# Adding the causal mask on TensorE instead of in VectorE's maxima, in a windowed attention stage

## The chip, the cores and the metric

The kernel runs on one core of one Trainium2 chip. The metric is the device time of the whole program in microseconds (us).

## The reference

Input x is 4 sequences of 1024 tokens with 256 features. It is normalised; a causal attention (16 heads of 16) and a two-layer transformer run side by side on the result, and the output is x + s * silu(f). The change touches only the local attention of the transformer, which runs once in each of two layers:

```python
qkv = h @ wqkv                       # 256 -> 3 x 512, 8 heads of 64
q = l2norm(q) * qs;  k = l2norm(k) * ksc
q, k = rotary_xpos(q, k)
# blocks of 128 queries see their own block of keys and the one before it
sim = einsum('bhwid,bhwjd->bhwij', bq * 8, bk)      # 128 x 256 per head and block
mask = (i < j) | (i > j + 128) | (j == -1)
sim = where(mask, -finfo.max, sim)
out = einsum(softmax(sim), bv);  x = x + out @ wo
```

## The kernel before

Everything is cut into 32 tiles of 128 tokens. `phase_window` handles the local attention of a layer, one tile w per step; five engines run their own instruction streams and meet at semaphores. Every engine but VectorE writes the steps as a loop of 4-step bodies (7 rounds) and 4 steps after it; VectorE's loop has bodies of 8 steps (3 rounds) and 8 after it.

What one step does, with the names in the code:

- TensorE (PE): `project` of tile w+2 (L1097, 18 products of 512 columns, into banks 1 to 3 of pX); `attend` of tile w: `turn_p` transposes the probabilities pn in four chunks into banks 0, 1, 3, 0 (L1106), `turn_k` and `turn_q` transpose the normalised q and k of tile w+1 (L1152, L1160) into banks 1 and 3, `values` multiplies with v (L1119); `turn_h` (L1075); `score` of tile w+1 in two halves of four heads (L1184) into pS, which has four PSUM banks, two heads in each; `output` (L1170).
- VectorE (DVE): `normalise` (reciprocal L1006, scaling L1009) in two halves, `unit` (L990), `copy_last` of the last chunk of transposed probabilities (L1014), `cosines` (L977), `sum_squares` (L984), `lo_out` (L1018), `maxima` of the first half, `lo_of` (L969), `maxima` of the second half, `residual` (L1023).
- ScalarE (ACT): `exps` of eight heads (L888), copies out of PSUM of q, k (L877, L881) and v (L912) of tile w+2, of chunks 0 to 2 of the probabilities (`copy_p`, L894), of k and q turned (`copy_kt` L902, `copy_qt` L916), squares (L908), the attention output (`copy_out`, L898) and the next input turned (`turned`, L872).
- GpSimd (POOL): rotary products and the inverse norm of tile w+2, released by pn_ready. It also wrote the three f32 masks once, at the end of the projection stage.

The maxima apply the mask: for each head one instruction reads the scores in pS and a mask of 128x256, writes the negated masked scores to `sm` in SBUF and the negated row maximum to `nmax`:

```python
for n in range(4 * hf, 4 * hf + 4):
    ins = dve.tensor_tensor_reduce(sm[:, n], pS[:, n // 2, n % 2], masks[:, 0 if t == 0 else 1 + t % 2],
                                   -1.0, BIG, ALU.add, ALU.min, nmax[:, n:n + 1])
```

The exponentials read `sm`. A score of the next tile waits for the maxima of the one before (max_ready), since both use pS. The copies of p on ScalarE signal pt_first, the one on VectorE pt_last; bank reuse in pX sets the waits: turn_p's chunk 1 waits for q_copied, chunk 2 for v_copied, chunk 3 for chunk 0's copy, turn_k for chunk 1's and turn_q for chunk 2's.

Of the kernel before, what the change touches and what calls it, by code (L numbers as in the profile page):

```python
# [21 lines left out]
P = 128  # L22
# [28 lines left out]
NEG = -1e30  # L51
# [30 lines left out]
def phase_project(nc, K, x, X, QKP, VA, wqk, wv):  # L82

    with ExitStack() as c:
# [99 lines left out]
        def _(pool):  # L184
# [27 lines left out]
            m = K.masks[:, :, :].rearrange("p m (s t) -> p m s t", s=2)  # L212
            for kind in range(3):
                own = kind // 2

                pool.affine_select(out=m[:, kind, own], in_=m[:, kind, own], compare_op=ALU.is_ge, fill=NEG,
                                   base=0, pattern=[[-1, P]], channel_multiplier=1).then_inc(masked, 1)
                prev = m[:, kind, 1 - own]
                if kind:
                    pool.affine_select(out=prev, in_=prev, compare_op=ALU.is_ge, fill=NEG,  # L220
                                       base=0, pattern=[[1, P]], channel_multiplier=-1).then_inc(masked, 1)
# [503 lines left out]
def phase_window(nc, K, W, F, layer, X, wqkv, wo, qk_scales, w1):  # L725
# [3 lines left out]
     tc, tsn, rr, qkn, v, kt, qt, sm, nmax, sums, rsum, pe_, pn, pt, oth, otl, x1, pX, pS) = W.tensors  # L729
# [18 lines left out]
    with nc.Block() as block:  # L748
# [116 lines left out]
        def _(act):  # L865
# [73 lines left out]
            def step(w, j, it):  # L939
# [22 lines left out]
        def _(dve):  # L962
# [76 lines left out]
            maxima(0, 0, 0)  # L1039
            lo_of(2, 2, 0)  # L1040
            dve.wait_ge(S["tab_ready"], ONE + 2 * layer + 2)
            maxima(0, 0, 1)

            def step(w, j, it, t):
# [5 lines left out]
                copy_last(w, j, it)  # L1050
# [4 lines left out]
                if a1:  # L1055
# [817 lines left out]
```

## Time and profile before

| what | value |
|---|---|
| time, median of 3 runs | 2126.86 us (2122.14 to 2127.53) |
| the profiled execution's own time | 2127.53 us |
| its span, first to last instruction | 2125.7 us |
| PE busy | 1902.0 us, 89% of the span |
| DVE busy | 1504.3 us, 71% |
| ACT busy | 1208.7 us, 57% |
| POOL busy | 961.0 us, 45% |
| mean granted TensorE clock | 0.942 of full speed |

The profile names each instruction by line of the kernel, engine, operation and tiles (out<-in). PE is TensorE's products, PEld its weight loads, which overlap them. Shares over the whole span average stages with different limits. A span is shorter than a time by what lies before the first and behind the last instruction.

### The profile page before, as it was taken

The page shows a single profiled execution, that of the slowest core. Times are in us where ns is not written, and L with a number is a line of the kernel's source. Part 1 is how long each engine was busy: PE and PEld are TensorE (multiplying, and loading weights), DVE is VectorE, ACT ScalarE, POOL GpSimd, SP SyncE. Part 2 cuts the span into 40 slices and gives each one's busy share as a digit, 9 for nine tenths or more (in the row PEclk, how much of TensorE's full clock was granted, in tenths as well). Part 3 has the DMA queues.
Part 4 walks back from the last instruction along what each step waited for, and adds up shares of the span by engine and source line. Part 5 has one row for each costly group of instructions (what it writes and reads, how often), then busy time and mean ns, then how long its engine had stood idle before and what let it go on. Part 6 is the DMA issues. An engine that isn't in the chain of part 4 may idle for free. (4 is left out here: it accounts for less than half of the span.)

```text
span 2125.7 us, 44153 instructions
## 1 busy us (share of the span) xinstructions
PE 1902.0 (89%) x13472; PEld 1376.4 (65%) x13472; DVE 1504.3 (71%) x3610; ACT 1208.7 (57%) x2501; POOL 961.0 (45%) x789
## 2 busy tenths in 40 slices
PE   5769999999997699999996999779999999699976
PEld 4633433343442588888885788668888887578865
DVE  5657778786882598989995554269898999555424
ACT  3314656565666477777774434257777777443323
POOL 3441112121121677777771433267777777143320
PEclk9868999999999799999997999879999999799988
DMA  5791645645540100000022121200000002212137
GB/s 203 270 213 27 90 66 72 87 68 74 78 62 21 47 28 28 26 25 25 25 68 65 30 59 50 93 13 25 25 25 25 25 26 69 62 30 59 51 117 244
DMA packets 165019, 143.35 MB, mean 67 GB/s; under 512 B 31298, under 2 KB 145406, under 8 KB 164734
## 3 DMA queue, kind: packets, MB, share of 16 engines
q1 hardware_dynamic: 163518, 140.14, 28.0%
q8 instruction: 74, 1.21, 0.2%
q10 hardware_dynamic: 1344, 1.31, 0.2%
q14 instruction: 83, 0.68, 0.1%
HBM read 90.80 MB, written 50.35 MB: 66 GB/s over the span
## 5 line engine op out<-in xcount | busy, mean ns | idle before, releaser
L654 DVE TENSOR_REDUCE ca_mx<-ca_pR 128x1 f32<-128x512 f32 (+3 forms) x768 | 375.8, 549 | 90.8 <-PE ca_pR L524 47.8
L631 ACT ACTIVATE ca_pr<-ca_pS 128x1024 f32<-128x1024 f32 (+3 forms) x384 | 300.4, 813 | 242.8 <-PE ca_pS L548 184.0
L811 POOL TENSOR_TENSOR w_tsn<-w_qk,w_tab 128x512 f32<-128x512 f32 x128 | 260.2, 2052 | 188.6 <-DVE w_pn L1009 171.9
L888 ACT ACTIVATE w_pe<-w_sm,w_nmax 128x256 f32<-128x256 f32 x512 | 253.3, 497 | 151.3 <-DVE w_nmax L1000 151.3
L463 POOL TENSOR_SCALAR_AFFINE_SELECT ca_pr<-ca_pr 128x256 f32<-128x256 f32 x256 | 103.9, 406 | 429.3 <-ACT ca_pr L631 427.0
L521 PE MATMUL ca_pR<-ca_ks,ca_qs 96*128 96x512 bf16 (+3 forms) x768 | 240.7, 350 | 18.9 <-DVEq L707 16.3
L1000 DVE CUSTOM_DVE_ANT_0 w_sm<-w_pS,masks 128x256 f32<-128x256 f32 x512 | 185.9, 420 | 31.9 <-PE w_pS L1184 19.4
L548 PE MATMUL ca_pS<-ca_qs,ca_ks 98*128 98x512 bf16 (+3 forms) x768 | 191.6, 333 | 15.1 <-issue 13.1
L521 PEld LDWEIGHTS ca_pR<-ca_ks,ca_qs 96*128 96x128 bf16 x768 | 73.4, 99 | 186.5 <-DVE ca_mx L654 125.4
L819 POOL TENSOR_TENSOR w_rs<-w_ssc,mhalf 128x16 f32<-128x16 f32 x64 | 187.5, 2930 | 5.3
L1009 DVE TENSOR_SCALAR w_pn<-w_pe,w_rsum 128x256 f32<-128x256 f32 x512 | 182.8, 419 | 4.6
L566 PE MATMUL ca_pO<-ca_pr,ca_va 128*32 128x512 f32 (+3 forms) x1536 | 164.1, 499 | 1.6 <-POOL ca_pr L463 0.8
L1106 PE MATMUL w_pX<-ident,w_pn 128*128 128x128 f32 x1024 | 138.9, 288 | 27.1 <-DVE w_pn L1009 26.2
L1097 PE MATMUL w_pX<-big_hi,w_thi 128*128 128x512 f32 x384 | 153.6, 400 | 8.3 <-DVE big_lo L965 8.3
L1319 POOL TENSOR_TENSOR f_alo<-f_af,f_ahi 128x512 fp32r<-128x512 f32 x80 | 105.5, 1324 | 117.1 <-ACT f_ahi L1371 117.1
L825 POOL TENSOR_TENSOR w_rr<-w_tc,w_tsn 128x1024 f32<-128x1024 f32 x64 | 153.7, 2401 | 0.0
L1097 PE MATMUL w_pX<-big_lo,w_thi 128*128 128x512 f32 x384 | 152.0, 396 | 0.0
L1097 PE MATMUL w_pX<-big_hi,w_tlo 128*128 128x512 f32 x384 | 151.9, 395 | 0.0
L1106 PEld LDWEIGHTS w_pX<-ident,w_pn 128*128 128x128 f32 x1024 | 121.4, 147 | 46.6 <-DVE w_pn L1009 31.0
L1504 PE MATMUL f_pH<-f_thi,big_hi 128*128 128x512 f32 x352 | 143.0, 406 | 9.1 <-DVE f_tlo L1407 8.3
L1504 PE MATMUL f_pH<-f_tlo,big_hi 128*128 128x512 f32 x352 | 140.9, 400 | 0.0
L1504 PE MATMUL f_pH<-f_thi,big_lo 128*128 128x512 f32 x352 | 140.5, 399 | 0.0
(163 smaller groups left out, 4416.4 us busy)
## 6 DMA issues: line engine op xcount, KB each, us to landing
QKP<-p_parts SPq DMA_DIRECT2D x32, 384.0 KB, 3.3
ca_qs<-QKP SPq DMA_DIRECT2D x96, 128.0 KB, 6.5
ca_ks<-QKP SPq DMA_DIRECT2D x96, 128.0 KB, 7.0
VA<-p_vaug SPq DMA_DIRECT2D x8, 1024.0 KB, 5.4
ca_va<-VA SPq DMA_DIRECT2D x16, 512.0 KB, 10.6
w_xt<-X SPq DMA_DIRECT2D x64, 128.0 KB, 2.0
X<-w_x SPq DMA_DIRECT2D x64, 128.0 KB, 1.7
f_hh<-X SPq DMA_DIRECT2D x32, 256.0 KB, 4.7
```

Of the source, the lines that this page charges most:

```text
L521: ins = pe.matmul(bank[:, 0:w], qs[0:SHIFT_ROW, u, h, i * P:(i + 1) * P], ks[0:SHIFT_ROW, u, h, k0:k0 + w], start=True, stop=not diag)
L548: ins = pe.matmul(pS[:, pair, hh, 0:w], ks[:, u, h, j * P:(j + 1) * P], qs[:, u, h, q0:q0 + w], start=True, stop=True)
L631: act.activation(pr[:, k % 2, pair, :, 0:w], pS[:, pair, :, 0:w], ACT.Exp, scale=CS).then_inc(p_ready, 1)
L654: dve.tensor_reduce(mx[:, i, h, ch:ch + 1], pR[jb % RING][:, 0:w], AX.X, ALU.max, negate=True).then_inc(ring_free, 1)
L811: pool.tensor_tensor(dst, src[:, :, ::-1, :], s, ALU.mult).then_inc(S["ts_ready"], 1)
L819: pool.tensor_tensor(rs[:, j % 2], ssc[:, :], K.mhalf[:, :], ALU.pow).then_inc(S["rs_ready"], 1)
L888: ins = act.activation(pe_[:, h], sm[:, n], ACT.Exp, bias=nmax[:, n:n + 1], scale=-1.0, accum_out=sums[:, h:h + 1])
L1000: ins = dve.tensor_tensor_reduce(sm[:, n], pS[:, n // 2, n % 2], masks[:, 0 if t == 0 else 1 + t % 2], -1.0, BIG, ALU.add, ALU.min, nmax[: ...
L1009: ins = dve.tensor_scalar(pn[:, h], pe_[:, h], rsum[:, h:h + 1], None, ALU.mult)
L1097: ins = pe.matmul(pX[:, 1 + z], t[:, j % 2, k], m[:, k, cols], start=i == 0, stop=i == len(terms) - 1)
L1106: ins = pe.transpose(pX[:, bank, o:o + P], pn[:, 2 * ch + hh, s * P:(s + 1) * P], K.ident[:, :])
L1504: ins = pe.matmul(pH[:, ch % 2, half], m[:, k, cols], t[:, j, k], start=i == 0, stop=i == len(terms) - 1)
```

## The change

The mask becomes a product: before a tile's scores, TensorE writes the mask into each bank of pS (the identity times a bf16 mask of 128x512, two heads wide, start=True), and the scores accumulate onto it (start=False). The maxima become one plain reduction of pS per half, the exponentials read pS, and `sm` goes. The mask of tile w+1 stands in `attend` of tile w behind the second chunk of `turn_p`, and waits for the exponentials of tile w. `score` no longer waits for max_ready. Chunk 1 of the transposed probabilities is copied by VectorE rather than ScalarE; chunk 0 is copied ahead of v. VectorE does both maxima behind `lo_of`, and its loop has bodies of 4 steps as on the other engines.

```diff
-            m = K.masks[:, :, :].rearrange("p m (s t) -> p m s t", s=2)
+            m = K.masks[:, :, :].rearrange("p m (h s t) -> p m h s t", h=2, s=2)
...
-                    ins = act.activation(pe_[:, h], sm[:, n], ACT.Exp, bias=nmax[:, n:n + 1], scale=-1.0,
+                    ins = act.activation(pe_[:, h], pS[:, bank, slot], ACT.Exp, bias=nmax[:, n:n + 1],
                                          accum_out=sums[:, h:h + 1])
...
             def copy_p(w, j, it, ch):
                 act.wait_ge(S["pt_ready"], ONE + 4 * (g0 + w) + ch + 1)
-                act.activation(pt[:, ch], pX[:, (0, 1, 3)[ch]], ACT.Copy).then_inc(S["pt_first"], 1)
+                act.activation(pt[:, ch], pX[:, (0, 1, 3, 0)[ch]], ACT.Copy).then_inc(S["pt_even"], 1)
...
+                copy_p(w, j, it, 0)
+                if a2:
                     copy_v(*a2)
-                for ch in range(3):
-                    copy_p(w, j, it, ch)
+                copy_p(w, j, it, 2)
...
-            def maxima(w, t, hf):
-
+            def maxima(w, j, it, hf):
                 dve.wait_ge(S["s_ready"], ONE + 2 * (g0 + w) + hf + 1)
-                dve.sem_inc(K.passed, 1)
-                for n in range(4 * hf, 4 * hf + 4):
-                    ins = dve.tensor_tensor_reduce(sm[:, n], pS[:, n // 2, n % 2], masks[:, 0 if t == 0 else 1 + t % 2],
-                                                   -1.0, BIG, ALU.add, ALU.min, nmax[:, n:n + 1])
-                ins.then_inc(S["max_ready"], 1)
+                dve.tensor_reduce(nmax[:, 4 * hf:4 * hf + 4],
+                                  pS[:, 2 * hf:2 * hf + 2].rearrange("p b h k -> p (b h) k"), AX.X, ALU.max,
+                                  negate=True).then_inc(S["max_ready"], 1)
...
-            def copy_last(w, j, it):
-                dve.wait_ge(S["pt_ready"], ONE + 4 * (g0 + w) + 4)
-                dve.tensor_copy(pt[:, 3], pX[:, 0]).then_inc(S["pt_last"], 1)
+            def copy_p(w, j, it, ch):
+                dve.wait_ge(S["pt_ready"], ONE + 4 * (g0 + w) + ch + 1)
+                dve.tensor_copy(pt[:, ch], pX[:, (0, 1, 3, 0)[ch]]).then_inc(S["pt_odd"], 1)
...
-                copy_last(w, j, it)
+                copy_p(w, j, it, 1)
+                copy_p(w, j, it, 3)
...
-                if a1:
-                    maxima(w + 1, (t + 1) % TPB, 0)
                 if a3:
                     lo_of(*a3)
                 if a1:
-                    maxima(w + 1, (t + 1) % TPB, 1)
+                    maxima(*a1, 0)
+                    maxima(*a1, 1)
                 residual(w, j, it)
 
-            with dve.Fori(0, NW // TPB - 1) as seq:
-                for t in range(TPB):
-                    step(seq * TPB + t, t % 4, seq * 2 + t // 4, t)
-            for t in range(TPB):
-                step(NW - TPB + t, t % 4, (NW - TPB + t) // 4, t)
+            steps(dve, step)
...
                 turn_p(w, j, it, 1, 1)
+                if nxt:
+                    mask(*nxt)
...
+            def mask(w, j, it):
+
+
+                kind = it % 2 if j == 0 else (2 if j % 2 else 1)
+                for b in range(4):
+
+                    pe.wait_ge(S["exp_done"], ONE + 2 * (g0 + w) + b // 2 + 1)
+                    pe.matmul(pS[:, b].rearrange("p h k -> p (h k)"), K.identb[:, :], masks[:, kind], start=True,
+                              stop=False)
+
...
-                if not isinstance(w, int) or w > 0:
-                    pe.wait_ge(S["max_ready"], ONE + 2 * (g0 + w) + hf - 1)
...
-                                        start=True, stop=True)
+                                        start=False, stop=slot == 1)
...
+            mask(0, 0, 0)
             score(0, 0, 0, 0)
...
-        K.masks = sb("masks", [P, 3, 2 * P], F32)
+        K.masks = sb("masks", [P, 3, 4 * P], BF16)
```

## Rows read from the trace of the kernel before

**Rows 1.** A stretch of the window stage (start:end, its length, busy us by engine, PEclk, DMA).

```profile
760.00:811.00 51.00, 50.95 (x416) 42.89 (x415) 47.04 (x132) 39.37 (x109) 38.55 (x20) 1.00 0.09 27
```

**Rows 2.** One step in order of time: start us, duration us, engine, line, operation.

```profile
1000.60 0.51 ACT L888 ACTIVATE w_pe<-w_sm,w_nmax 128x256 f32<-128x256 f32 x1 [2.22 <-DVE w_nmax L1000]
...
1001.22 0.40 PE L1097 MATMUL w_pX<-big_hi,w_thi 128*128 128x512 f32 x1
...
1004.55 0.58 ACT L877 ACTIVATE w_qk<-w_pX 128x512 f32<-128x512 f32 x1
...
1004.90 1.14 DVE L1009 TENSOR_SCALAR w_pn<-w_pe,w_rsum 128x256 f32<-128x256 f32 x4
...
1005.33 2.02 PE L1106 MATMUL w_pX<-ident,w_pn 128*128 128x128 f32 x16
...
1006.03 1.57 ACT L894 ACTIVATE w_pt<-w_pX 128x512 f32<-128x512 f32 x3
...
1007.27 0.63 PE L1152 MATMUL w_pX<-ident,w_qkn 128*128 128x128 f32 x4
1007.39 0.69 DVE L1014 COPY w_pt<-w_pX 128x512 f32<-128x512 f32 x1 [0.21 <-PE w_pX L1106]
...
1007.94 0.60 ACT L902 ACTIVATE w_kt<-w_pX 128x512 f32<-128x512 f32 x1 [0.34 <-PE w_pX L1152]
...
1009.38 0.59 ACT L916 ACTIVATE w_qt<-w_pX 128x512 f32<-128x512 f32 x1
...
1010.28 0.60 ACT L898 ACTIVATE w_oth<-w_pX 128x512 fp32r<-128x512 f32 x1 [0.31 <-PE w_pX L1119]
...
1010.53 2.00 PE L1184 MATMUL w_pS<-w_kt,w_qt 64*128 64x256 f32 x16
...
1011.88 0.42 DVE L1000 CUSTOM_DVE_ANT_0 w_sm<-w_pS,masks 128x256 f32<-128x256 f32 x1 [0.27 <-PE w_pS L1184]
...
1013.38 0.51 ACT L888 ACTIVATE w_pe<-w_sm,w_nmax 128x256 f32<-128x256 f32 x1 [2.22 <-DVE w_nmax L1000]
...
1014.00 0.40 PE L1097 MATMUL w_pX<-big_hi,w_thi 128*128 128x512 f32 x1
```

**Rows 3.** TensorE in the causal stage, in order of time: bf16 products and f32 transposes.

```profile
400.07 0.60 PE L548 MATMUL ca_pS<-ca_qs,ca_ks 98*128 98x512 bf16 x2 [2.98 <-issue]
400.51 0.38 PE L521 MATMUL ca_pR<-ca_ks,ca_qs 96*128 96x512 bf16 x1
...
406.23 0.22 PE L524 MATMUL ca_pR<-ca_mask_q,identb 128*128 128x128 bf16 x1
406.29 0.61 PE L574 MATMUL ca_pR<-ident,ca_ot 128*128 128x128 f32 x4
406.73 0.38 PE L548 MATMUL ca_pS<-ca_qs,ca_ks 98*128 98x256 bf16 x2
```

**Rows 4.** Groups of instructions, 900 to 1100 us: count, busy us, mean ns.

```profile
L984 DVE TENSOR_REDUCE w_ss<-w_sq 128x16 f32<-128x1024 f32 x16 | 19.5, 1220 | 2.1 <-ACT w_sq L908 0.5
```

**Rows 5.** A boundary of VectorE's loop, in order of time.

```profile
1617.69 0.60 ACT L898 ACTIVATE w_oth<-w_pX 128x512 fp32r<-128x512 f32 x1 [0.31 <-PE w_pX L1119]
...
1622.38 0.42 DVE L1023 TENSOR_TENSOR w_x<-w_pX,w_xt 128x256 f32<-128x256 f32 x1
...
1625.16 0.18 DVE L1006 RECIPROCAL w_rsum<-w_sums 128x4 f32<-128x4 f32 x1 [2.36 <-ACT w_pe L888]
...
1626.57 1.09 PE L1106 MATMUL w_pX<-ident,w_pn 128*128 128x128 f32 x8 [0.90 <-DVE w_pn L1009]
...
1632.00 0.60 ACT L898 ACTIVATE w_oth<-w_pX 128x512 fp32r<-128x512 f32 x1 [0.31 <-PE w_pX L1119]
```

**Rows 6.** The ends of a layer, in order of time, and the stretch 1120 to 1135 us.

```profile
727.89 0.42 DVE L1000 CUSTOM_DVE_ANT_0 w_sm<-w_pS,masks 128x256 f32<-128x256 f32 x1 [6.01 <-POOL w_tab L839]
...
1119.99 3.67 PE L1106 MATMUL w_pX<-ident,w_pn 128*128 128x128 f32 x16 [3.67 <-DVE w_pn L1009]
...
1120.00:1135.00 15.00, 11.91 (x92) 10.64 (x92) 8.54 (x32) 7.88 (x23) 0.00 (x0) 0.81 0.03 10
```

More of the change, by code:

```diff
@@ L210, in _ @@
             pool.wait_ge(masked, ONE + 1)
-            m = K.masks[:, :, :].rearrange("p m (s t) -> p m s t", s=2)
+            m = K.masks[:, :, :].rearrange("p m (h s t) -> p m h s t", h=2, s=2)
             for kind in range(3):
                 own = kind // 2
-                pool.affine_select(out=m[:, kind, own], in_=m[:, kind, own], compare_op=ALU.is_ge, fill=NEG,
-                                   base=0, pattern=[[-1, P]], channel_multiplier=1).then_inc(masked, 1)
-                prev = m[:, kind, 1 - own]
+                pool.affine_select(out=m[:, kind, :, own], in_=m[:, kind, :, own], compare_op=ALU.is_ge, fill=NEG,
+                                   base=0, pattern=[[0, 2], [-1, P]], channel_multiplier=1).then_inc(masked, 1)
+                prev = m[:, kind, :, 1 - own]
                 if kind:
                     pool.affine_select(out=prev, in_=prev, compare_op=ALU.is_ge, fill=NEG,
-                                       base=0, pattern=[[1, P]], channel_multiplier=-1).then_inc(masked, 1)
+                                       base=0, pattern=[[0, 2], [1, P]], channel_multiplier=-1).then_inc(masked, 1)
                 else:
@@ L728, in phase_window @@
     (wo_st, wo_hi, wo_lo, scales, tab, xt, hs, thi, tlo, qk, sq, ss, ssc, rs,
-     tc, tsn, rr, qkn, v, kt, qt, sm, nmax, sums, rsum, pe_, pn, pt, oth, otl, x1, pX, pS) = W.tensors
+     tc, tsn, rr, qkn, v, kt, qt, nmax, sums, rsum, pe_, pn, pt, oth, otl, x1, pX, pS) = W.tensors
     qkv_st, qkv_hi, qkv_lo = W.weights
@@ L1038, in _, with step @@
                     unit(0, 0, 0)
-            maxima(0, 0, 0)
+            maxima(0, 0, 0, 0)
             lo_of(2, 2, 0)
             dve.wait_ge(S["tab_ready"], ONE + 2 * layer + 2)
-            maxima(0, 0, 1)
-            def step(w, j, it, t):
+            maxima(0, 0, 0, 1)
+            def step(w, j, it):
                 a1, a2, a3 = (ahead(w, j, it, n) for n in (1, 2, 3))
@@ L1109, in values @@
             def values(w, j, it, ch):
-                if ch < 3:
-                    pe.wait_ge(S["pt_first"], ONE + 3 * (g0 + w) + ch + 1)
+                if ch % 2 == 0:
+                    pe.wait_ge(S["pt_even"], ONE + 2 * (g0 + w) + ch // 2 + 1)
                 else:
-                    pe.wait_ge(S["pt_last"], ONE + g0 + w + 1)
+                    pe.wait_ge(S["pt_odd"], ONE + 2 * (g0 + w) + ch // 2 + 1)
                 for s in range(2):
@@ L1134, in attend @@
                 turn_p(w, j, it, 2, 3)
-                pe.wait_ge(S["pt_first"], ONE + 3 * (g0 + w) + 1)
+                pe.wait_ge(S["pt_even"], ONE + 2 * (g0 + w) + 1)
                 turn_p(w, j, it, 3, 0)
                 if nxt:
-                    pe.wait_ge(S["pt_first"], ONE + 3 * (g0 + w) + 2)
+                    pe.wait_ge(S["pt_odd"], ONE + 2 * (g0 + w) + 1)
                     turn_k(*nxt)
-                    pe.wait_ge(S["pt_first"], ONE + 3 * (g0 + w) + 3)
+                    pe.wait_ge(S["pt_even"], ONE + 2 * (g0 + w) + 2)
                     turn_q(*nxt)
@@ L1729, in window_tensors @@
         sb("v", [P, 4, INNER], F32), sb("kt", [P, KI, 2, P], F32), sb("qt", [P, KI, P], F32),
-        sb("sm", [P, LH, 2 * P], F32), sb("nmax", [P, LH], F32), sb("sums", [P, LH], F32), sb("rsum", [P, LH], F32),
+        sb("nmax", [P, LH], F32), sb("sums", [P, LH], F32), sb("rsum", [P, LH], F32),
         sb("pe", [P, LH, 2 * P], F32), sb("pn", [P, LH, 2 * P], F32), sb("pt", [P, 4, 512], F32),
@@ L1773, in program @@
             "q_ready", "k_ready", "v_ready", "q_copied", "v_copied", "max_ready", "exp_done", "pt_ready",
-            "pt_first", "pt_last", "kt_ready", "kt_copied", "qt_ready", "qt_copied", "ot_ready", "ot_hi", "ot_lo",
+            "pt_even", "pt_odd", "kt_ready", "kt_copied", "qt_ready", "qt_copied", "ot_ready", "ot_hi", "ot_lo",
             "tc_ready", "qkn_ready", "s_ready", "wo_ready"), {"qkv_loaded": 3, "x_loaded": 4, "x1_stored": 2})
```

## The prediction

> **What bounds the kernel now.** I read the table of slices first: outside the window stage (two layers of it, about 700 to 1143 us and 1400 to 1829 us) nothing changes but a few mask fills on GpSimd, which then waits for the others, so only this stage counts. Next the stretches of 51 us inside it [rows 1]. TensorE is busy 50.95 of 51.00 us at a granted clock of 1.00, VectorE 47.04, ScalarE 39.37. A busy share alone proves little, so the third view is one tile of the stage in order of time [rows 2]. Exponentials of one tile begin at 1000.60 and of the next at 1013.38: a step is 12.78 us. Project products begin at 1001.22 and again at 1014.00, also 12.78. Between them TensorE goes from group to group without a wait on another engine: project to about 1005.3, the transposes of p (16 in 2.02), of k at 1007.27 and of q, the values, scores at 1010.53, output, next project. ScalarE on the other hand idles 2.22 us before each first exponential, waiting for the maxima. So TensorE's stream sets the step.
>
> The second candidate is the closed chain score, maxima, exponentials, normalise, transposes of p, and so on to the next score. Its closest approach is at the third chunk of p: the second half of pn ends at 1004.90 + 1.14 = 1006.04, the third chunk starts at half of the 2.02 us group, 1005.33 + 1.01 = 1006.34. It has 0.3 us to spare [rows 2]. Both lie within 2.5% of each other; the change decides which of them grows.
>
> **The change, part by part.**
>
> *Masks on TensorE.* Four bf16 products of 128x128 by 128x512 are added per tile. The window stage has none such, but the causal stage has bf16 products of 512 columns: two of them take from 400.07 to 400.51, 0.22 us each at full clock [rows 3]. 4 x 0.22 = 0.88 us. They stand between chunks 1 and 2 of the transposes of p, which are f32. Does a change of type cost? A bf16 product of 128 columns at 406.23 is followed by an f32 transpose 0.06 us later, and four transposes take 0.44 us until the next bf16 product at 406.73, 0.11 each, as in the window stage (0.126) [rows 3, 2]. So nothing is added. Lower bound of the group: 0, were it all to fall where TensorE waits; but there is no such place in the steady step [rows 1, 2]. Upper bound: the same four at the full duration of a project product, 0.40 us [rows 2], with no overlap, 1.6 us; I take 0.88, the measured spacing of the same form. The Trainium skill, TensorE: Matmul & The Clock Gate, section Back-to-back issue gap, gives about 131 ns per product of 512 columns in a sustained stream of weight loads and products, and about 216 ns for an isolated one. The trace agrees with the second (0.22 us [rows 3]) and not with the first; by 131 ns, an estimate from that page, the four would cost 0.52 us and the whole change come to about +30.
>
> *Does the mask wait?* Each waits until the exponentials of the tile are done, because they now read the scores in PSUM. In a step they end where copy_q begins, 1004.55, and the mask stands after two chunks of p, at 1006.34: 1.8 us of cover. In exchange, score no longer waits for maxima of an earlier tile, a wait that had long been met: nothing. Accumulating scores (start=False) are the same eight products on the same rows and banks: nothing.
>
> *Maxima.* Eight fused mask-and-maximum instructions become two reductions of 128x1024. From the first of a half (1011.88) to the exponentials it now takes 1.50 us [rows 2]. A reduction of 1024 elements takes 1.22 [rows 4]; it reads PSUM, where 512 elements take 0.69 in copy_last [rows 2], in line with it. Saved are 0.28 us before the exponentials and some 0.3 us behind them. lo_of moves ahead of the first maxima, by the length of one 256-wide instruction, 0.42 (as the residual's in [rows 5]). All of this is in VectorE's and ScalarE's chain and not on TensorE's; at nothing, covered by TensorE's stream. Without this cover it would be worth -0.3 to +0.1 us a step.
>
> *Exponentials from PSUM.* Eight per step take 3.95 us, 1000.60 to 1004.55, 0.49 each [rows 2]. PSUM as a source gives 0.60 for 512 elements (copies of p and q) against 0.51 for 256 from SBUF, so no growth is to be seen; and ScalarE's 2.22 us of idling covers even 0.1 us more on each. Nothing.
>
> *The moved copies.* Chunk 1 of p goes from ScalarE (0.6, spacing about 0.5) to VectorE (0.69). Here the new waits sit, so I laid out the new step, counting from the first project product as 0. Transposes of p chunk 0 at 4.11; its copy can start 0.67 later (as copy_kt follows turn_k, 1007.27 to 1007.94), 4.8 to 5.4; then copy_v, now queued behind it, to 5.9. Chunk 2 of p overwrites v's bank and waits for that, but TensorE has the masks to do from 5.1 to 6.0: hidden by 0.1 us, and without masks it would be a stall of 0.8. VectorE: normalise ends near 4.6, unit near 5.8, copy of chunk 1 near 6.5; turn_k wants that bank at 7.05: hidden by 0.5. Copy of chunk 2 on ScalarE ends at 7.4, turn_q comes at 7.5. copy_kt 7.7 to 8.3, squares to 9.3, copy_qt to 9.8, scores at 10.2: hidden by 0.4 (0.56 now: 1009.97 to 1010.53). GpSimd's start, pn_ready, comes earlier. No wait lands on TensorE, though three have 0.1 us left; if each ran over by 0.1, a step would gain 0.3.
>
> *VectorE's loop.* It now runs in bodies of 8 tiles, then in bodies of 4. At a boundary the residual ends, and the next reciprocal comes after 2.36 us of idling [rows 5], though exponentials had long been done. Copies of the output then stand 14.31 us apart (1617.69 to 1632.00) instead of 12.78: 1.53 lost. It happens twice a layer, four times, 6.1 us. With bodies of 4 there are 6 returns a layer, 12. Now the residual ends 5.11 after the copy of the output starts (1617.69 to 1622.80), which is 1.39 after the next project's start in a steady step (1010.28 + 5.11 against 1014.00). In the new step scores start at 10.2, maxima 1.35 later, two reductions take 2.4 and the residual 0.42, which ends 0.75 after the next step's 0; with the same 2.36 the reciprocal is at 3.1, transposes of p 1.41 later (1625.16 to 1626.57) at 4.5 instead of 4.11, and the copy of chunk 1 costs a further 0.1: 0.5 each, 6 us, no change. If the stall hangs on the length of the body, it vanishes and 6.1 us are won. Neither is shown; bounds -6 and (full 1.53 at 12 places) +12. I take -3, midway between the two workings. The Trainium skill, Runtime: NRT & Kernel Launch, section Instruction fetch mechanics, says that a branch to a page that is no longer held in the engine's instruction memory waits for a fetch. The trace has such a stall in rows 5; by that rule a body half as long may stay held, which is the -6.
>
> *Ends of a layer.* The first mask of a layer lies before VectorE's 6.01 us wait for the second table, which holds the maxima anyway: nothing. [rows 6] The masks of step 0 and step 30 run at the lower of the two clock levels: there TensorE had just idled, 16 transposes take 3.67 us instead of 2.02 and the mean clock of the stretch is 0.81 [rows 6]. 0.88 x 3.67 / 2.02 = 1.6 each, four of them 6.4. These steps, and the last, wait for the maxima as well: -0.3 each, in sum -1 (fewer than six steps count, since some are covered by project).
>
> **The sum.** 31 masks a layer fall inside steps, 29 at full clock: 58 x 0.88 = 51.0; + 6.4; - 3; - 1 = +53.4. Against the profiled execution's own 2127.53 us (span 2125.7 and 1.8 outside) this gives 2180.9. That execution lies 0.67 above the median 2126.86, well inside what I can resolve; I forecast 2181.
>
> **The rivals.**
>
> 1. *TensorE's stream grows by the masks* (forecast). For it: [rows 1, 2, 3]. 2181; own range 2171 to 2192, from the loop's -6 to +6 and 0.80 to 0.97 a step.
> 2. *The masks cost less, as weight loads and products overlap better than spacing shows.* If a product cost no more than its share of the weight loads, as a transpose does (2.02 / 16 = 0.126 us [rows 2]), the four would take 0.50: 58 x 0.50 + 3.7 - 4 = +29, so 2156. Against it: the bf16 products of 512 columns are spaced 0.22 [rows 3]. The Trainium skill's 131 ns, named above, would be this case.
> 3. *A new wait takes hold.* copy_v behind copy of chunk 0, chunk 1 behind unit, or turn_q; it decides once copies are over 0.1 us later than laid out. 0.3 us in 58 steps is 17: 2198; with full loop stalls (+12) 2210.
> 4. *The chain through VectorE and ScalarE, not TensorE, sets the step, and it gets shorter* (the other side). Place: maxima to exponentials; price: -0.28 us in 60 steps, -17, so 2110. It decides if a mask is absorbed in waits that busy time hides. For it: the 2.22 us in which ScalarE waits for the maxima. Against it: TensorE is busy all of the time [rows 1], and the chain has 0.3 us to spare [rows 2].
> 5. *Nothing changes*: masks absorbed and chain unchanged, 2127. Only a mixture of 4 and a small part of 1 gives this.
>
> **How the numbers follow.** Chances: 0.64, 0.10, 0.17, 0.05, 0.04. The range must leave out at most 2 in 10: it reaches down into rival 2 and up into rival 3, 2160 to 2204. 0.3% of this kernel (6 us) is about what a measurement can tell from no change: faster 0.05, same 0.04, slower 0.91.
>
> **What would show it.** Right: output copies 13.66 us apart in the steady stage; TensorE still busy 50.9 of 51 at clock 1.00; mask products spaced 0.21 to 0.23; the wait of ScalarE before the exponentials still about 2 us; VectorE's busy time in the stage down. Wrong: mask spacing of 0.13 (rival 2); TensorE waiting before chunk 2 of p or before turn_k or turn_q (rival 3); TensorE idle time in the step now and a period below 12.78 (rival 4). A stall of VectorE every four tiles, or none, decides the loop term.

## The result and the profile after

The kernel after takes 2176.16 us, the median of four runs (2172.04 to 2183.09), against 2124.5 us for the kernel before (four runs, 2121.87 to 2127.53). The ratio is 1.0234, with an interval of 1.0221 to 1.0248: slower by 2.3%. 2181 us had been forecast. The profiled execution took 2176.68 us, its span is 2174.9 us, which is 49.2 more than before, where +53.4 had been forecast.

Where do the 49.2 us lie? As a clock for the steps I took the starts of the attention output's copy (`copy_out`, L898), 32 in a layer. After, in the steady stage, in order of time:

```profile
999.35 0.60 ACT L898 ACTIVATE w_oth<-w_pX 128x512 fp32r<-128x512 f32 x1 [0.32 <-PE w_pX L1113]
1013.28 0.60 ACT L898 ACTIVATE w_oth<-w_pX 128x512 fp32r<-128x512 f32 x1 [0.32 <-PE w_pX L1113]
1026.90 0.60 ACT L898 ACTIVATE w_oth<-w_pX 128x512 fp32r<-128x512 f32 x1 [0.31 <-PE w_pX L1113]
1040.68 0.60 ACT L898 ACTIVATE w_oth<-w_pX 128x512 fp32r<-128x512 f32 x1 [0.31 <-PE w_pX L1113]
```

These are steps of 13.93, 13.62 and 13.78; with the next one, four steps take 55.10, a mean of 13.78. Before, the same copies repeat at 12.78, 12.78, 12.78, 12.91, together 51.24 [rows 2 has one such step]. So a steady step costs 0.97 more and not 0.88. Over the first 29 intervals of a layer the growth is 24.87 us in the first layer and 24.95 in the second. It would be 5.3 more, had the four intervals of 14.1 to 14.3 at the returns of VectorE's loop [rows 5] not gone: with them counted out it is 55.1 us in 58 steps, 0.95 each. The last two intervals of a layer together got shorter, by 0.93 in the first layer and 1.52 in the second. What is left is small: -0.5 at the start of layer 1, +0.8 between the layers, +1.5 at the very end.

The stretch of [rows 1], in the kernel after (same columns):

```profile
760.00:811.00 51.00, 50.85 (x415) 41.22 (x414) 48.67 (x72) 34.02 (x93) 32.31 (x20) 1.00 0.07 20
```

TensorE is again busy nearly all of the time, 50.85 of 51.00 at a granted clock of 1.00, and VectorE is busier (48.67 against 47.04), although its instructions fell from 132 to 72. The row hides short waits of TensorE: a product lasts longer (0.40) than the distance to the next one (0.22), so its end covers a late successor. The order of time shows them. One step after, TensorE, VectorE, ScalarE and GpSimd in order of time (start, duration):

```profile
1002.36 0.47 ACT L888 ACTIVATE w_pe<-w_pS,w_nmax 128x256 f32<-128x256 f32 x1 [2.14 <-DVE w_nmax L998]
1003.06 0.40 PE L1091 MATMUL w_pX<-big_hi,w_thi 128*128 128x512 f32 x1
...
1003.70 2.40 POOL L825 TENSOR_TENSOR w_rr<-w_tc,w_tsn 128x1024 f32<-128x1024 f32 x1
...
1004.54 2.50 DVE L1007 TENSOR_SCALAR w_pn<-w_pe,w_rsum 128x256 f32<-128x256 f32 x4
...
1007.16 1.14 DVE L1007 TENSOR_SCALAR w_pn<-w_pe,w_rsum 128x256 f32<-128x256 f32 x4
1007.17 1.04 PE L1100 MATMUL w_pX<-ident,w_pn 128*128 128x128 f32 x8
...
1007.81 0.60 ACT L894 ACTIVATE w_pt<-w_pX 128x512 f32<-128x512 f32 x1 [0.72 <-PE w_pX L1100]
1008.05 1.03 PE L1177 MATMUL w_pS<-masks,identb 128*128 128x512 bf16 x4
1008.30 0.59 ACT L912 ACTIVATE w_v<-w_pX 128x512 f32<-128x512 f32 x1
1008.73 3.10 POOL L811 TENSOR_TENSOR w_tsn<-w_qk,w_tab 128x512 f32<-128x512 f32 x2 [2.63 <-DVE w_pn L1007]
1009.02 0.86 PEld L1100 LDWEIGHTS w_pX<-ident,w_pn 128*128 128x128 f32 x8 [0.44 <-issue]
1009.03 1.09 PE L1100 MATMUL w_pX<-ident,w_pn 128*128 128x128 f32 x8
1009.35 1.50 DVE L1012 COPY w_pt<-w_pX 128x512 f32<-128x512 f32 x2
1010.27 0.63 PE L1148 MATMUL w_pX<-ident,w_qkn 128*128 128x128 f32 x4 [0.15 <-issue]
1010.76 2.15 DVE L978 TENSOR_TENSOR w_tc<-w_qk,w_tab 128x1024 f32<-128x1024 f32 x1
1013.53 2.00 PE L1188 MATMUL w_pS<-w_kt,w_qt 64*128 64x256 f32 x16
1014.23 0.25 POOL L817 TENSOR_SCALAR w_ssc<-w_ss 128x16 f32<-128x16 f32 x1 [2.41 <-DVE w_ss L985]
1014.89 1.21 DVE L998 TENSOR_REDUCE w_nmax<-w_pS 128x4 f32<-128x1024 f32 x1
```

Three things are to be seen. The masks cost what was expected: 1.03 from the first one's start (1008.05) to the last one's end, which is three spacings of 0.21 and a duration of 0.40. The transposes of p take 0.88 (1007.17 to the first mask) for eight, 0.11 each. They are no faster than before: the first eight of the step in [rows 2], by themselves, last the same 1.04:

```profile
1005.33 1.04 PE L1106 MATMUL w_pX<-ident,w_pn 128*128 128x128 f32 x8
```

At 0.11 each, the sixteen of before would have been followed by k's transposes after 1.76; it was 1.94 (1005.33 to 1007.27). So the kernel before already had 0.18 us of short waits of TensorE in a step, which [rows 1] hides too. Just before them v's copy ends (1006.13) and `unit` ends (1007.18); that TensorE waited for these is my reading. And after the change TensorE waits twice in a step, for longer. The masks are through at 1008.05 + 4 x 0.22 = 1008.93, but the third chunk starts at 1009.03: v, which stands in the same bank, is being copied until 1008.30 + 0.59 = 1008.89. At 0.11 each the eight transposes would be through at 1009.91, but k's start at 1010.27, behind the first of VectorE's two copies, which ends at 1009.35 + half of 1.50 = 1010.10. That is 0.10 + 0.36, and this is the step of 13.93. Over the 25 steps of 760 to 1110 us the waits put down to v's copy sum to 7.4 us in 20 places, with 5.8 us of issue beside them, and those for a copy of probabilities to 3.1 us in 13.

VectorE shows something else. The first half of the scaling takes 2.50 where the second takes 1.14, and the cosines take 2.15. In the step before, the first half had been long too, though less, and the cosines took 1.41:

```profile
1002.92 1.80 DVE L1009 TENSOR_SCALAR w_pn<-w_pe,w_rsum 128x256 f32<-128x256 f32 x4
```

It is one instruction each time that is long; after the change the first of the four scalings, by itself:

```profile
1004.54 1.71 DVE L1007 TENSOR_SCALAR w_pn<-w_pe,w_rsum 128x256 f32<-128x256 f32 x1
```

It ends at 1006.25, just behind GpSimd's addition (L825, 1003.70 + 2.40 = 1006.10). The cosines end at 1012.91, 1.08 behind GpSimd's two multiplications (1008.73 + 3.10 = 1011.83), which fits their having waited for these too. The groups of instructions of the whole run (count, busy us, mean ns, idle before) show the exponentials from PSUM, the scalings and the reductions:

```profile
L888 ACT ACTIVATE w_pe<-w_pS,w_nmax 128x256 f32<-128x256 f32 x512 | 234.4, 484 | 142.0 <-DVE w_nmax L998 142.0
...
L1007 DVE TENSOR_SCALAR w_pn<-w_pe,w_rsum 128x256 f32<-128x256 f32 x512 | 227.3, 505 | 4.5
...
L998 DVE TENSOR_REDUCE w_nmax<-w_pS 128x4 f32<-128x1024 f32 x128 | 150.0, 1209 | 15.6 <-POOL w_tab L839 12.2
```

The reduction is 1.209 us, as [rows 4] let expect; an exponential did not grow (0.484). At the ends of a layer the masks run at the lower clock level, as forecast:

```profile
1146.48 1.91 PE L1177 MATMUL w_pS<-masks,identb 128*128 128x512 bf16 x4
...
1148.19 1.20 PE L1100 MATMUL w_pX<-ident,w_pn 128*128 128x128 f32 x8
```

Here four masks take 1.71 us to the next transpose, 0.43 each, at a granted clock of 0.53 (1144.90 to 1148.20).

### The profile page after: what moved, and what is told of

The parts are those of the page before. It is cut to its first block and busy times, and to the rows that moved or that the text cites. A ratio compares the mean times of both kernels' runs of the same rounds, so it can differ in the third digit from the quotient of the medians.

```text
span 2174.9 us, 43531 instructions
## 1 busy us (share of the span) xinstructions
PE 1953.3 (90%) x13728; PEld 1388.4 (64%) x13728; DVE 1583.2 (73%) x2778; ACT 1168.5 (54%) x2437; POOL 904.7 (42%) x789
## 5 line engine op out<-in xcount | busy, mean ns | idle before, releaser
L888 ACT ACTIVATE w_pe<-w_pS,w_nmax 128x256 f32<-128x256 f32 x512 | 234.4, 484 | 142.0 <-DVE w_nmax L998 142.0
L811 POOL TENSOR_TENSOR w_tsn<-w_qk,w_tab 128x512 f32<-128x512 f32 x128 | 202.8, 1605 | 176.9 <-DVE w_pn L1007 161.2
L1007 DVE TENSOR_SCALAR w_pn<-w_pe,w_rsum 128x256 f32<-128x256 f32 x512 | 227.3, 505 | 4.5
L1100 PE MATMUL w_pX<-ident,w_pn 128*128 128x128 f32 x1024 | 145.2, 287 | 22.7 <-DVE w_pn L1007 22.2
L998 DVE TENSOR_REDUCE w_nmax<-w_pS 128x4 f32<-128x1024 f32 x128 | 150.0, 1209 | 15.6 <-POOL w_tab L839 12.2
L825 POOL TENSOR_TENSOR w_rr<-w_tc,w_tsn 128x1024 f32<-128x1024 f32 x64 | 153.3, 2396 | 0.0
```

Of the source, the lines that this page charges most:

```text
L811: pool.tensor_tensor(dst, src[:, :, ::-1, :], s, ALU.mult).then_inc(S["ts_ready"], 1)
L888: ins = act.activation(pe_[:, h], pS[:, bank, slot], ACT.Exp, bias=nmax[:, n:n + 1], accum_out=sums[:, h:h + 1])
L1007: ins = dve.tensor_scalar(pn[:, h], pe_[:, h], rsum[:, h:h + 1], None, ALU.mult)
L1100: ins = pe.transpose(pX[:, bank, o:o + P], pn[:, 2 * ch + hh, s * P:(s + 1) * P], K.ident[:, :])
```

## The experiments

All ratios are to the kernel before, run on the same chip in the same rounds.

**One part alone: the products.** The kernel before, plus four bf16 products of the same shape (identity times a tile of zeros) where the masks would stand. The scores overwrite them.

```diff
+            def extra(w, j, it):
+                for b in range(4):
+                    pe.wait_ge(S["max_ready"], ONE + 2 * (g0 + w) + b // 2 - 1)
+                    pe.matmul(pS[:, b].rearrange("p h k -> p (h k)"), K.identb[:, :], K.wide[:, :], start=True,
+                              stop=True)
...
                 turn_p(w, j, it, 1, 1)
+                if nxt:
+                    extra(*nxt)
```

> The kernel before, with nothing of the change but its cost on TensorE: four bf16 products of 128x128 by 128x512 per tile behind chunk 1 of the transposes of p, written into the score banks and overwritten by the scores (start=True), so that masks and results stay as before. Theory A (TensorE's stream sets the step, a product costs its measured spacing of 0.22 us): the steady step grows from 12.78 to 13.66, ratio 1.022 to 1.026. Rival (a product costs no more than its share of weight loads, 0.13 us): step 13.28, ratio about 1.013. Rival (the chain through maxima and exponentials sets the step): step 12.78, ratio 1.000.

Measured: 2185.12 us, ratio 1.0285 (1.0269 to 1.03), slower than the whole change. The step is 13.79, not 13.66. In order of time, one step of it:

```profile
1004.10 2.44 DVE L1009 TENSOR_SCALAR w_pn<-w_pe,w_rsum 128x256 f32<-128x256 f32 x4
...
1006.59 0.86 PEld L1106 LDWEIGHTS w_pX<-ident,w_pn 128*128 128x128 f32 x8 [0.52 <-DVE w_pn L1009]
...
1010.07 2.37 DVE L977 TENSOR_TENSOR w_tc<-w_qk,w_tab 128x1024 f32<-128x1024 f32 x1
```

The transposes of p now wait 0.52 for the scaling, and they do so in every step (13.8 us in 25 places, 760 to 1110 us; the sums of waits below are of this stretch too). This is the closed chain that had 0.3 us to spare [rows 2]: from the last chunk's copy through cosines, square sums, the maxima in eight instructions, residual and scaling takes VectorE 10.9 us, and then the transposes with the products between them 2.9, together 13.8. The products stand in this chain and in TensorE's stream alike, so they alone would leave its distance to the stream as it was. What made it the longer one is VectorE: the cosines take 2.37 (1.41 before) and the first half of the scaling 2.44 (1.80 before), and both again meet GpSimd. The first steps of the layer show it growing:

```profile
741.65 1.77 DVE L1009 TENSOR_SCALAR w_pn<-w_pe,w_rsum 128x256 f32<-128x256 f32 x4
...
755.11 2.18 DVE L1009 TENSOR_SCALAR w_pn<-w_pe,w_rsum 128x256 f32<-128x256 f32 x4
...
768.63 2.44 DVE L1009 TENSOR_SCALAR w_pn<-w_pe,w_rsum 128x256 f32<-128x256 f32 x4
```

The steps that hold them are 13.45, 13.45 and 13.68 long, the next four 13.78 or 13.79; in the first two TensorE did not wait for the scaling at all.

**The change without its products.** The kernel after, with no masks; scores start afresh and wait for the exponentials.

```diff
-                if nxt:
-                    mask(*nxt)
...
+                if not isinstance(w, int) or w > 0:
+                    pe.wait_ge(S["exp_done"], ONE + 2 * (g0 + w) + hf + 1)
...
-                                        start=False, stop=slot == 1)
+                                        start=True, stop=True)
```

> The changed kernel without the four mask products: scores start their own banks, so nothing is masked and the result is that of unmasked attention; waits on the exponentials stay. Theory A1 (the masks cover the wait for v's copy, which now stands behind the copy of chunk 0): chunk 2 of the transposes of p starts no earlier, TensorE waits about 0.9 us for ScalarE's copy of v, and the step stays near 13.7; ratio to before 1.019 to 1.025. Rival A2 (the four products are all of the cost and nothing else of the change costs anything): the step falls to 12.8 to 12.9, ratio to before 0.997 to 1.004.

Measured: 2174.92 us, 1.0226 (1.021 to 1.0241), the same as with masks. The steps repeat at 13.57, 13.79, 13.78 and 14.0. TensorE, in order of time:

```profile
1008.06 1.04 PE L1100 MATMUL w_pX<-ident,w_pn 128*128 128x128 f32 x8
...
1009.92 1.09 PE L1100 MATMUL w_pX<-ident,w_pn 128*128 128x128 f32 x8 [0.81 <-ACT w_v L912]
...
1011.25 0.63 PE L1146 MATMUL w_pX<-ident,w_qkn 128*128 128x128 f32 x4 [0.24 <-DVE w_pt L1012]
```

A wait for v's copy stands where the masks stood, and one for chunk 1's copy before k's transposes. By starts, eight transposes needing 0.88, chunk 2 comes 0.98 late (1008.06 to 1009.92) and k's another 0.45 (1009.92 to 1011.25). With the 12.60 that the step before needs without its waits (12.78 - 0.18) that gives 14.03, and this step is one of 14.0. The rest of the change costs, without the masks, as much as the whole; the masks lie in the wait that the copies make, or the other way round. Neither part's cost can be read by taking the other away.

**Which of the moved copies.** The run before this one, with v copied ahead of chunk 0 again.

```diff
-                copy_p(w, j, it, 0)
                 if a2:
                     copy_v(*a2)
+                copy_p(w, j, it, 0)
                 copy_p(w, j, it, 2)
```

> The changed kernel without the four mask products (the result is that of unmasked attention) and with v's copy ahead of chunk 0's again, as before. Theory A2' (with masks and the wait for v both gone, TensorE's stream sets the step): 12.8 to 12.9, ratio to before 0.998 to 1.004. Theory B (a second chain, from the last copy of p through cosines, square sums, output, maxima and normalise on VectorE, slowed where GpSimd works at the same time, back to the transposes of p, is nearly as long): VectorE has about 13.15 us of work a step and the step stays at 13.1 to 13.4, ratio 1.008 to 1.016.

Measured: 2148.8 us, 1.011 (1.009 to 1.0131), a step of 13.31 (every fourth 13.53). v's copy no longer shows as a wait, and 0.4 us a step came back. The rest moved to the next:

```profile
1002.17 0.63 PE L1146 MATMUL w_pX<-ident,w_qkn 128*128 128x128 f32 x4 [0.68 <-DVE w_pt L1012]
```

k's transposes wait for chunk 1's copy, now on VectorE behind the scaling and `unit`, 13.5 us in 27 places. That is the price of moving this copy to VectorE when no masks cover it. It is theory B of the expectation, which put the step at 13.1 to 13.4, a closed chain through VectorE; so this run does not show TensorE's stream by itself.

**Masks twice.** The kernel after, each mask written two times (the second overwrites the first).

```diff
-                    pe.matmul(pS[:, b]..., K.identb[:, :], masks[:, kind], start=True, stop=False)
+                    for _ in range(2):
+                        pe.matmul(pS[:, b]..., K.identb[:, :], masks[:, kind], start=True, stop=_ == 0)
```

> The changed kernel with each mask product issued twice (the second overwrites the first, so the result is the same). Both chains hold the products, TensorE's stream and the one through VectorE: each theory expects the step to grow by 0.88 from 13.78 to 14.66, ratio to before 1.047 to 1.050. If a further product were hidden, as the first four seem to be by the run without masks: no growth, 1.023.

Measured: 2209.19 us, 1.0396 (1.0377 to 1.0415). That lies between what was expected with the second four at full price (14.66) and with them hidden (13.78): the step grew by 0.54, to 14.32. Here TensorE has no idle left. The stretch 862 to 1066 us (columns as in [rows 1]):

```profile
862.00:1066.00 204.00, 204.00 (x1595) 164.85 (x1595) 171.48 (x284) 132.15 (x368) 124.29 (x72) 1.00 0.07 23
```

And TensorE in order of time:

```profile
1004.20 1.03 PE L1100 MATMUL w_pX<-ident,w_pn 128*128 128x128 f32 x8
...
1005.08 1.89 PE L1178 MATMUL w_pS<-masks,identb 128*128 x8
1006.80 1.04 PE L1100 MATMUL w_pX<-ident,w_pn 128*128 128x128 f32 x8
```

Eight masks take 1.72 us (1005.08 to 1006.80), 0.215 each, and the transposes beside them 0.88 for eight. 14.32 less four masks is 13.46. This would be TensorE's step with four masks and no waits; the kernel after takes 0.32 more.

**Take the waits away, keep the masks.** Two kernels. The first moves only the squares and their sums: ScalarE squares the next q and k right behind v's copy, and VectorE sums them ahead of the cosines.

```diff
                     copy_v(*a2)
+                    squares(*a2)
                 copy_p(w, j, it, 2)
                 if a1:
                     copy_kt(*a1)
-                if a2:
-                    squares(*a2)
...
-                    cosines(*a2)
                     sum_squares(*a2)
+                    cosines(*a2)
```

> The changed kernel with the squares on ScalarE behind v's copy (in its idle time before chunk 2's copy) and the square sums on VectorE ahead of the cosines; same work and result. GpSimd then gets its sums 2 us earlier and its addition should end before VectorE scales the first half of the probabilities. Theory B (that collision and the wait behind it hold part of the step): scaling of the first half falls from 2.5 to about 1.2 us, TensorE no longer waits for it, step 13.55 to 13.7, ratio to before 1.016 to 1.021. Theory A (TensorE's stream alone sets the step): 13.78 as before, 1.0234, though the scaling gets faster.

Measured: 2164.29 us, 1.0195 (1.0176 to 1.0214), with an even step of 13.63. The first scaling half fell from 2.50 to 1.55 and the cosines to 1.21:

```profile
1011.72 1.55 DVE L1006 TENSOR_SCALAR w_pn<-w_pe,w_rsum 128x256 f32<-128x256 f32 x4
```

The groups of the stretch 862 to 1066 us show who holds whom (count, busy us, mean ns, idle before). First the kernel after:

```profile
L817 POOL TENSOR_SCALAR w_ssc<-w_ss 128x16 f32<-128x16 f32 x15 | 3.8, 251 | 36.1 <-DVE w_ss L985 36.1
...
L1007 DVE TENSOR_SCALAR w_pn<-w_pe,w_rsum 128x256 f32<-128x256 f32 x120 | 54.6, 516 | 1.1
...
L978 DVE TENSOR_TENSOR w_tc<-w_qk,w_tab 128x1024 f32<-128x1024 f32 x15 | 32.3, 2156 | 0.0
```

And this experiment:

```profile
L817 POOL TENSOR_SCALAR w_ssc<-w_ss 128x16 f32<-128x16 f32 x15 | 15.7, 1047 | 19.1 <-DVE w_ss L984 19.1
...
L1006 DVE TENSOR_SCALAR w_pn<-w_pe,w_rsum 128x256 f32<-128x256 f32 x120 | 39.6, 391 | 1.1
...
L977 DVE TENSOR_TENSOR w_tc<-w_qk,w_tab 128x1024 f32<-128x1024 f32 x15 | 18.2, 1215 | 0.0
```

VectorE does these two groups in 29 us less (15.0 and 14.1). GpSimd pays a part of it: its small L817, which now comes while the cosines run, takes 1.05 in place of 0.25. Chunk 1's copy no longer shows as a wait. What is left of TensorE's waits for another engine is the one for v's copy, 7.1 us in 19 places.

The second kernel also copies v first, and puts the squares between chunk 0's and chunk 2's copies.

```diff
-                copy_p(w, j, it, 0)
                 if a2:
                     copy_v(*a2)
+                copy_p(w, j, it, 0)
+                if a2:
+                    squares(*a2)
                 copy_p(w, j, it, 2)
```

> The changed kernel with v's copy ahead of chunk 0's, the squares between the copies of chunks 0 and 2 on ScalarE, and the square sums ahead of the cosines on VectorE. All masks and all work of the change stay. If what is above TensorE's own 13.46 in the changed kernel are the waits for copies and the late scaling: step 13.46 to 13.5, ratio 1.012 to 1.017. If the waits only move to turn_k or turn_q: 13.6 or more, 1.019 and up.

Measured: 2153.95 us, 1.014 (1.0125 to 1.0155), all 29 steps at 13.45 or 13.46. Eight transposes of p stand directly behind the masks and k's directly behind them, 0.88 later:

```profile
1000.31 1.04 PE L1100 MATMUL w_pX<-ident,w_pn 128*128 128x128 f32 x8
...
1001.19 0.60 PE L1148 MATMUL w_pX<-ident,w_qkn 128*128 128x128 f32 x4
```

13.45 is the value that the doubled masks had given by subtraction. So TensorE's stream with masks is 13.45: the 12.60 of before without waits and 0.86 for four masks are 13.46. It is 0.64 above the mean step of before (51.24 / 4 = 12.81), because the masks filled the 0.18 that TensorE had waited there and the interval of 12.91 in every fourth step is gone. The 0.32 up to the mean step of after (55.10 / 4 = 13.77) are waits for copies.

**The chain in the first experiment, relieved.** The kernel of the first experiment, with chunk 3's copy on ScalarE, so that VectorE's part of the chain loses 0.69.

```diff
-                for ch in range(3):
+                for ch in range(4):
                     copy_p(w, j, it, ch)
...
-                copy_last(w, j, it)
```

> The run with the products alone, and besides it the copy of the last chunk of p moved from VectorE to ScalarE, which idles 2.4 us a step there. No work is added or left out for TensorE. Theory B (in the run with the products alone the chain through VectorE sets the step, 13.79, while TensorE's stream needs 13.46): 0.69 us less on VectorE, the step falls to 13.45 to 13.5, ratio to before 1.014 to 1.021. Theory A (the products cost 1.0 us on TensorE whatever VectorE does): 13.79, 1.0285 again.

Measured: 2160.8 us, 1.0175 (1.016 to 1.019), steps of 13.45 and two per layer of 14.4 to 14.6. The cosines are back at 1.22. The 13.79 of the first experiment was indeed set by VectorE's chain, and with it out of the way 13.45 comes out a third time, with the maxima of before.

**The loop's bodies.** The kernel after with VectorE's bodies of 8 steps, as before had them; and the kernel before with VectorE's 32 steps written out.

```diff
-            steps(dve, step)
+            with dve.Fori(0, NW // TPB - 1) as seq:
+                for t in range(TPB):
+                    step(seq * TPB + t, t % 4, seq * 2 + t // 4)
+            for t in range(TPB):
+                step(NW - TPB + t, t % 4, (NW - TPB + t) // 4)
```

> The changed kernel with VectorE's loop again in bodies of 8 tiles. If a long body is what stalls VectorE at its return: the 2.4 us idling comes back twice a layer and costs 0.7 us each, as VectorE has more spare time in the longer step; 3 us in all, ratio to before about 1.025 against 1.0234, and instruction fetches rise towards those of before. If bodies of 4 and 8 stall alike: no difference, 1.0234.

Measured: 2176.97 us, 1.025 (1.0234 to 1.0266), not to be told from the kernel after (2176.16 us); that the ratio is the 1.025 expected for a stall is chance. There is no stall at VectorE's returns; at one of them the reciprocal waits like any other:

```profile
836.88 0.18 DVE L1004 RECIPROCAL w_rsum<-w_sums 128x4 f32<-128x4 f32 x1 [0.44 <-ACT w_pe L888]
```

So it is not the number of steps in the body that makes the 2.36 us of [rows 5]. What differs is its length in instructions: in 204 us VectorE runs 523 instructions before and 300 after, 33 and 20 in a step, so a body of 8 steps has about 260 before and 160 after (waits not counted). The two kernels that add the products to the kernel before keep the long body and have the stall (14.3 to 14.6). The instruction loads go the same way: one of the two instruction queues of the profile carries 83 packets in the kernel before and in these two, 60 here and 55 in the kernel after. One interval of this run, the last but one of a layer, is 16.36 us where the kernel after has 15.11; I have no explanation for that one.

```diff
-            with dve.Fori(0, NW // TPB - 1) as seq:
-                for t in range(TPB):
-                    step(seq * TPB + t, t % 4, seq * 2 + t // 4, t)
-            for t in range(TPB):
-                step(NW - TPB + t, t % 4, (NW - TPB + t) // 4, t)
+            for w in range(NW):
+                step(w, w % 4, w // 4, w % TPB)
```

> The kernel before with VectorE's 32 steps written out, no loop within a layer. If the return to the start of the body stalls VectorE: four stalls of 1.4 to 1.5 us vanish, -6 us, ratio 0.997. If the stall is one of any crossing of that much code (fetch in a straight line): they stay, ratio 1.000.

Measured: 2121.94 us, 0.9977 (0.9968 to 0.9986). The intervals of 14.1 to 14.3 are gone, 12.91 stands in their place; in each layer one of 13.12 or 13.13 appeared. The stall hangs on the return of a long body. The Trainium skill, Runtime: NRT & Kernel Launch, section Instruction fetch mechanics, says that an engine holds two pages of instructions and that a branch to one not held waits for a fetch. The runs agree as far as the direction goes (the long body stalls, the short and the written-out one do not); they do not show the length at which it begins.

**Can the kernel before go faster?** The kernel just told, with VectorE's steps written out, and the next input's transposes behind the scores rather than ahead of them; and the same with chunk 3's copy on ScalarE.

```diff
-                if a3:
-                    turn_h(*a3)
                 if a1:
                     score(*a1, 0)
                     score(*a1, 1)
+                if a3:
+                    turn_h(*a3)
                 output(w, j, it)
```

> The kernel before with VectorE's steps written out and, on TensorE, the transposes of the next input moved from ahead of the scores to behind them. The values use half the array's columns, the transposes all of it, the scores half its rows; each change of these shows 0.17 us of TensorE idling, and this order has one fewer. If that idling is TensorE's own and its stream sets the step of the kernel before: 0.17 us in 62 steps, -10 us, and -5 from the written-out steps: ratio 0.992 to 0.994. If the chain through VectorE sets it, or the idling moves elsewhere: -5 only, 0.998.

Measured: 2115.78 us, 0.9956 (0.9941 to 0.9972), a step of 12.74. The expected 0.992 to 0.994 was not reached. k's transposes now wait for ScalarE's copy of chunk 1 (5.0 us in 21 places), so a step won 0.07 of its mean of 12.81 and no more.

> The kernel before with VectorE's steps written out, the transposes of the next input behind the scores, and the last chunk of p copied by ScalarE. No masks on TensorE. If in the run with the scores first the chain through VectorE took over at 12.74: with 0.69 us less on it TensorE's stream is alone and shows its missing change of form, step 12.6, ratio 0.984 to 0.988. If the idling of 0.17 us only moved to another place: step 12.74 and ratio 0.996.

Measured: 2115.49 us, 0.9953 (0.9939 to 0.9966), the same step of 12.74. The expectation (0.984 to 0.988) failed by far. Two rows of one step:

```profile
1002.05 0.42 PEld L1141 LDWEIGHTS w_pX<-ident,w_qkn 128*128 128x128 f32 x4 [0.23 <-ACT w_pt L894]
...
1007.42 0.38 ACT L872 ACTIVATE w_thi<-w_pX 128x256 fp32r<-128x256 f32 x1 [1.73 <-PE w_pX L1068]
```

k's transposes wait for ScalarE's copy, and ScalarE itself now waits 1.73 us for the later transposes of the input, with the exponentials queued behind that. Both kernels beat the kernel before by 0.45%, of which about half is the loop.

## Why the prediction was right, and where not

The sign, the size (2181 against 2176, range 2160 to 2204) and the kind of cause came out: TensorE's stream sets the step and the masks lengthen it. But the 49.2 us are made up otherwise than the 53.4 were, and rival 3 holds in part. That 2181 came so near is partly luck: the steady steps came out 4.1 above the forecast, the loop and the ends 8.3 below it.

- **Masks, 0.88 a step.** Right as a price of the products: 0.215 each, 0.86 for four (masks twice). Rival 2 is refuted by the same rows. With it goes the 131 ns that the Trainium skill, TensorE: Matmul & The Clock Gate, section Back-to-back issue gap, gives for a product of 512 columns in a sustained stream. Mis-sized as a growth of the step, which is 0.64 without new waits. The step that failed is "there is no such place in the steady step": TensorE waited 0.18 us in a step of before, behind a busy share of 50.95 in 51.00, and the masks filled that. The 0.126 that the working took for a transpose was 0.11 and these waits.
- **"No wait lands on TensorE."** This step failed. The margins of 0.1 us that the working had left were not there: 0.32 us a step are waits for v's copy and for chunk 1's copy (13.77 against 13.45 in the best order). The prediction had named the places and the price, 0.3 a step, but gave it 0.17. "Without masks it would be a stall of 0.8" was near: 0.98 by starts, 0.81 of them TensorE's idling in the row. The two waits have different reasons. v's copy came as laid out, ending 5.83 behind the first project product (laid out: 5.9). But the masks, laid out to end at 6.0, were through at 5.87, as they began at 4.99 and not at 5.1, and the transposes behind v's copy started 0.14 after its end. Chunk 1's copy came 0.5 late (7.04 against 6.5), because `normalise` ended at 5.24 and not at 4.6: in the step of before, which the layout follows, its first half took 1.80, and it takes 2.50. With this half at 1.55 (the square sums early) only the wait for v's copy was left. The two misses partly cancel: 0.86 for the masks, -0.2 for the old waits and +0.3 for the new ones make the 0.95 of the 58 steps.
- **Maxima, at nothing, "covered by TensorE's stream".** Right for the kernel as changed, wrong as a statement about the part. With the products in and the old maxima and copies kept, the closed chain sets the step (13.79, waits for the scaling in every step), and the ratio is 1.0285. What used up its 0.3 us to spare was not the products, which lengthen stream and chain alike, but the instructions of VectorE that ran into GpSimd's. Whether the shorter maxima by themselves would have prevented it, no run shows.
- **Exponentials from PSUM, nothing.** Right for the step. They even got a little shorter: from the first one to q's copy 3.61 us (1002.36 to 1005.97), where it had been 3.95.
- **VectorE's busy time would fall.** Wrong: in 51 us it rose from 47.04 to 48.67. The work fell, but the scaling and the cosines are held up behind GpSimd.
- **The loop, -3 (between -6 and +12).** It was near the lower bound: -5.3. All four stalls went. The choice of the midpoint was no reading of a row. The ranges of rivals 1 and 3 add the loop's bounds to a 2181 that has the -3 in it already, so 2192 and 2210 should be 2195 and 2213, and 2171 should be 2173.
- **Ends, +6.4 and -1.** The half-clock masks cost 1.71 each, as forecast (1.6). But the growth did not reach the time: the last two intervals of a layer together shrank by 0.93 in the first layer and 1.52 in the second, and all that lies outside the steady steps gives -0.6, where +5.4 was forecast. This is the largest error of a single term. That TensorE waits there for the scaling or the maxima in any case, which hides what TensorE itself pays, is my reading of the rows (it had waited 4.26 us ahead of step 30's transposes); no run isolates it.

The table of what was forecast and what came, for the profiled execution:

| term | forecast | measured |
|---|---|---|
| 58 steady steps | +51.0 | +55.1 (about 0.64 stream and 0.3 new waits each) |
| VectorE's loop | -3 | -5.3 |
| ends of layers and the tail | +5.4 | -0.6 (49.2 - 55.1 + 5.3) |
| sum | +53.4 | +49.2 |

Left open: why GpSimd gives way in some orders and VectorE in others beyond the order of their starts; the one interval of 16.36; the length of body from which the return stalls.

## What to carry to other kernels

When the busy engine has a second chain 0.3 us behind it, price an added operation on both. Here the added products lengthened both alike, and in the run with them alone the chain still overtook the stream, by what shifted on VectorE. A busy share of 50.95 in 51.00 still hid waits of 0.18 us a step, which a comparison of starts (eight transposes against sixteen) shows. A part of a change that covers another part's wait has no cost of its own; removing the masks gained nothing until the copies were put back too. And in a layout of a new step, recompute which of VectorE's instructions will meet GpSimd's, and take margins of 0.1 us as none.

## What the runs showed of the hardware that was not expected

- VectorE and GpSimd hold each other up for whole instructions. A scaling of 128x256 that takes about 0.29 us while GpSimd idles (1.14 for four) took 1.71 and ended 0.15 behind GpSimd's addition; a multiplication of 128x1024 took 2.15, against 1.22 with the square sums early. In other orders GpSimd pays instead: its multiplication takes 2.06 (before) and 2.12 (no masks, v first) against 1.57 (after), and its small L817 1.05 against 0.25. Merely reordering gave 0.4% (1.0234 to 1.0195). The Trainium skill, SBUF — State Buffer, section SBUF: two separate sides, says that VectorE and GpSimd share a pair of ports, that the instruction which starts first holds it to its end, and that the other is blocked meanwhile. It says so of VectorE's instructions in a mode that uses two ports or with two inputs in SBUF, the latter only against an instruction of GpSimd that reads SBUF. The trace agrees as to the order: the 1.71 us end with the addition that had started 0.84 us earlier. Which mode the scaling ran in, no run shows.
- f32 transposes of 128x128 come at 0.11 us, with bf16 products beside them (after) and without (eight take 1.04 in the kernel before and in the one without masks alike).
- At the lower clock level (granted clock 0.53) a bf16 product of 512 columns comes every 0.43 us, at the higher (1.00) every 0.215.
